# Pair attention over image rows: keys in three blocks of 64, and one shape of TensorE tile for projections and attention

**Trace summary.** How to read it: one execution, slowest core, us unless ns; L and a number is a source line. 1 busy time by engine, 2 the same in 40 slices (tenths; PEclk the granted TensorE clock), 3 DMA queues, 4 the chain that set the end, 5 groups by cost and what they waited for, 6 DMA issues and landing times.

```text
span 647.6 us, 34834 instructions
## 1 busy us (share of the span) xinstructions
PE 602.3 (93%) x14162; PEld 419.6 (65%) x14162; DVE 528.2 (82%) x799; ACT 510.4 (79%) x1026; POOL 398.0 (61%) x347
## 2 busy tenths in 40 slices
PE   5768499989999999999999999999999999999994
PEld 4543276656767677767677767677776777676763
DVE  4777368868888888888888888888888888888895
ACT  4659487867888888888888888888888888888882
POOL 5728146655666666666666666666666666666663
PEclk9978699989999999999999999999999999999998
DMA  9900112222222222222222222222222222222211
GB/s 271 321 20 3 44 33 58 70 52 75 65 64 66 73 73 69 64 67 67 73 73 71 58 65 73 73 72 66 64 66 73 73 70 64 67 67 73 73 52 42
DMA packets 56835, 47.94 MB, mean 74 GB/s; under 512 B 7200, under 2 KB 56800, under 8 KB 56800
## 3 DMA queue, kind: packets, MB, share of 16 engines
q1 hardware_dynamic: 56800, 47.48, 27.3%
HBM read 19.14 MB, written 9.44 MB: 44 GB/s over the span
## 4 chain that ended last, share of the span: by engine, by line
PE 82%; SPq 4%; DMA 4%; DVE 4%; issue 3%; ACT 3%; POOL 0%; DVEq 0%; ACTq 0%; POOLq 0%
PE ps L875 19%; PE ps L835 19%; PE ps L861 13%; PE ps L883 11%; PE ps L899 8%; PE ps L852 6%; PE ps L844 5%; DMA x_dup<-x_all 3%; SPq L291 2%; DVE x_all L601 1%; ACT x_sq L441 1%; DMA x_all<-in_x 1%; SPq L292 1%; PE ps L733 1%; ACT x_all L400 1%
## 5 line engine op out<-in xcount | busy, mean ns | idle before, releaser
L369 POOL TENSOR_TENSOR prob<-prob,ebias 128x768 f32<-128x768 f32 x192 | 271.3, 1413 | 210.5 <-ACT prob L486 210.5
L672 DVE RECIPROCAL rec<-den 128x192 f32<-128x192 f32 x192 | 257.4, 1342 | 0.1
L653 DVE SCALAR_TENSOR_TENSOR prob<-ps,mask_f,bias 128x768 f32<-128x768 f32 x192 | 153.8, 801 | 21.3 <-PE ps L835 19.9
L835 PE MATMUL ps<-qk 32*64 32x192 f32 (+1 forms) x3072 | 148.0, 350 | 1.1 <-DVE prob L653 1.1
L492 ACT ACTIVATE prob<-prob 128x768 f32<-128x768 f32 x192 | 133.9, 698 | 10.6 <-DVE prob L653 4.7
L486 ACT ACTIVATE prob<-ps 128x768 f32<-128x768 f32 x192 | 126.4, 658 | 1.7 <-PE ps L835 1.0
L835 PEld LDWEIGHTS ps<-qk 32*64 32x64 f32 (+1 forms) x3072 | 85.6, 158 | 43.3 <-issue 30.2
L665 DVE SCALAR_TENSOR_TENSOR den<-e_gate,ps 128x192 f32<-128x192 f32 x192 | 61.9, 352 | 56.1 <-PE ps L883 56.0
L861 PE MATMUL ps<-x_dup,w_qk 64*128 64x384 f32 x384 | 90.3, 547 | 12.6 <-DMA x_dup<-x_all 5.9
L875 PE MATMUL ps<-prob,v_keys 128*32 128x192 f32 x1536 | 100.2, 331 | 0.9 <-ACT v_keys L472 0.9
L362 POOL TENSOR_TENSOR o_gated<-o_sb,rec 128x384 f32<-128x384 f32 x96 | 96.6, 1007 | 5.4 <-DVE rec L672 5.4
(11 more groups left out here) (107 smaller groups left out, 564.0 us busy)
## 6 DMA issues: line engine op xcount, KB each, us to landing
x_dup<-x_all SPq DMA_DIRECT2D x192, 96.0 KB, 2.1
x_all<-in_x SPq DMA_DIRECT2D x12, 768.0 KB, 7.0
x_nat<-in_x SPq DMA_DIRECT2D x96, 96.0 KB, 1.9
out<-o_out SPq DMA_DIRECT2D x96, 96.0 KB, 1.7
wv_in<-in_L_conv_w_v SPq DMA_DIRECT2D x2, 32.0 KB, 5.9
wg_in<-in_L_conv_w_g SPq DMA_DIRECT2D x2, 32.0 KB, 6.0
wq_sb<-in_L_conv_w_q SPq DMA_DIRECT2D x1, 32.0 KB, 6.3
wk_sb<-in_L_conv_w_k SPq DMA_DIRECT2D x1, 32.0 KB, 5.4
```

The lines of the kernel that those rows point to most:

```text
L369: pool.tensor_tensor(tile, tile, table, ALU.mult).then_inc(p_high, 1)
L653: dve.scalar_tensor_tensor(out=probs_of(par, heads, part), in0=scored(heads, part), scalar=mask_f[:, part:part + 1], in1=table, op0=ALU.mu ...
L672: dve.reciprocal(rec[:, par, r, :], den[:, r, :]).then_inc(rec_ok, 1)
L835: last = pe.matmul(dst, qk[rows, par, 1, r, keys], qk[rows, par, 0, r, :], start=True, stop=True, tile_position=(E * h, at))
```

**Old kernel.**

| | before |
|---|---|
| median of 3 runs | 646.84 us (646.24 to 648.14) |
| profiled execution, its own time | 649.44 us |
| span of the profile | 647.6 us |
| PE busy (matmul) | 602.3 us, 93%, 14162 instructions |
| PEld busy (weight load) | 419.6 us, 65% |
| DVE (VectorE) busy | 528.2 us, 82% |
| ACT (ScalarE) busy | 510.4 us, 79% |
| POOL (GpSimd) busy | 398.0 us, 61% |
| chain that ended last | PE 82% of the span |

**Computes.**

```python
xn = _gn(x)                                        # (1, 192, 192, 64), 32 groups
bias = jnp.einsum('bijd,dh->bhij', xn, w_b)
q, k, v = (jnp.einsum('brnd,dhe->brhne', xn, w.reshape(64, 4, 32)) for w in (w_q, w_k, w_v))
scores = jnp.einsum('brhie,brhje->brhij', q, k) * scale + bias[:, None]
scores = jnp.where(mask[:, None, None, None, :], scores, -1e9)
o = jnp.einsum('brhij,brhje->brhie', jax.nn.softmax(scores, axis=-1), v)
gates = jax.nn.sigmoid(xn @ w_g + b_g)
out = x + (o.transpose(0, 1, 3, 2, 4).reshape(1, 192, 192, 128) * gates) @ w_o
```

**Modification.** All keys lie in three blocks of 64, with one row of the pair on each half of the partitions. A pair's scores are one stage of 24 matmuls on 32x64 tiles, computed two pairs ahead into banks 0 to 5, three blocks of a head to one and a half banks. The projections of queries, keys, gate and values and the whole attention are matmuls on 64x32 tiles; the output projection stays on 128x32. Queries and keys are projected into banks 2 and 3, gate and values into 4 and 5, so they share banks with the scores and wait until those have been read. The queries and keys in SBUF have one buffer in place of two. The values of a pair are copied in one instruction of 384 columns in place of two of 256. The bias tables are built as three full blocks, and their rows are copied by VectorE in place of ScalarE.

```diff
+        QK_BANK, GV_BANK, O_BANK = 2, 4, 6
+        SIX_BANKS = ((2, 0, 1), (3, 4, 5))
         qk_ps = bank[:, QK_BANK:QK_BANK + 2, 0:UW]
+        gate_ps = bank[:, GV_BANK:GV_BANK + 2, 0:N]
+        v_ps = bank[:, GV_BANK:GV_BANK + 2, N:N + HE + HE // 2]
...
+        def block_ps(h, c):
+
+            b = h % 2 * CHUNKS + c
+            return bank[:, SIX_BANKS[h // 2][b // 2], N * (b % 2):N * (b % 2 + 1)]
...
+                def qk_copy(q):
                     act.wait_ge(qk_mm, q + 1)
-                    after(act, s_mm[1], q - 1)
-                    act.activation(qk[:, par, :, :, :].rearrange("p a r n -> p a (r n)"), qk_ps, ACT.Copy).then_inc(qk_ok, 1)
+                    after(act, s_mm[1], q)
+                    act.activation(qk[:, :, :, :].rearrange("p a r n -> p a (r n)"), qk_ps, ACT.Copy).then_inc(qk_ok, 1)
...
+                def values(q, par):
+
+                    after(act, pv_mm, q - 1)
+                    act.activation(v_keys[:, par, :, :], v_ps, ACT.Copy).then_inc(v_ok, 1)
...
+                    if runs(p + 2) and not guard:
+                        probs_bare(p + 2, par, 0)
+                        probs_bare(p + 2, par, 1)
+                        probs_low(p + 2, par, 0)
+                    if runs(p + 3):
+                        qk_copy(p + 3)
+                    if runs(p + 2):
+                        gates(p + 2, par)
+                        values(p + 2, par)
...
+                def scores(q, par, part):
+
+                    dve.wait_ge(s_mm[part], q + 1)
+                    after(dve, pv_mm, q - 1)
+                    dve.tensor_tensor(six_in_banks(probs_of(par, LOW), part), scored(LOW, part),
+                                      six_in_banks(bias[:, 0:H // 2, :, :], part), ALU.add).then_inc(s_ok[part], 1)
...
+                            scores(p + 2, par, 0)
+                            scores(p + 2, par, 1)
+                    if runs(p - 2):
+                        residual(p - 2, par)
+                    if runs(p):
+                        reciprocals(p, par, 0)
+                        reciprocals(p, par, 1)
...
             def products(guard):
-                def score(p, par, part):
-                    if part == 0:
-                        pe.wait_ge(qk_ok, p + 1)
-                        after(pe, out_ok, p - 3)
-                    before = p if part == 0 else p + 1
-                    after(pe, s_ok[1 - part], before)
+                def apart(q):
+
+                    if not isinstance(q, int):
+                        pe.nop(nofuse=True)
+
+                def score(q):
+                    pe.wait_ge(qk_ok, q + 1)
+                    after(pe, v_ok, q)
+                    after(pe, s_ok[1], q)
+                    for c in range(CHUNKS):
+                        if c == 2:
+                            pe.wait_ge(s_first, q + 1)
+                        for h in range(H):
+                            for r in range(2):
+                                rows, half = slice(E * h, E * (h + 1)), slice(KC * r, KC * (r + 1))
+                                last = pe.matmul(block_ps(h, c)[half, :], qk[rows, 1, r, KC * c:KC * (c + 1)], qk[rows, 0, r, :],
+                                                 start=True, stop=True, tile_position=(E * h, KC * r))
+                        last.then_inc(s_mm[c - 1] if c > 0 else s_first, 1)
+
+                def project_qk(q, four):
+                    pe.wait_ge(dup_in[four], 8 * (q - four) + 32)
+                    after(pe, s_ok[0], q)
                     if not guard:
-                        after(pe, e_ok[1 - part], before)
-                    for r in range(2):
+                        after(pe, e_ok[0], q)
+                    apart(q)
+                    for a in range(2):
+                        rows = slice(C * a, C * (a + 1))
                         for h in range(H):
-                            rows = slice(E * h, E * (h + 1))
-                            if part == 0:
-                                dst, keys, at = bank[:, h, N * r:N * (r + 1)], slice(0, P), 0
-                            else:
-                                dst, keys, at = bank[JB * r:JB * (r + 1), h, 0:N], slice(P, N), JB * r
-                            last = pe.matmul(dst, qk[rows, par, 1, r, keys], qk[rows, par, 0, r, :],
-                                             start=True, stop=True, tile_position=(E * h, at))
-                    last.then_inc(s_mm[part], 1)
-
-                def gate(p, four):
-                    after(pe, oc_ok, 2 * p)
-                    after(pe, den_ok, 2 * p)
+                            cols = slice(h * E, (h + 1) * E)
+                            last = pe.matmul(qk_ps[cols, a, :], w_qk[rows, cols], x_dup[rows, four, :, :].rearrange("p r n -> p (r n)"),
+                                             start=True, stop=True, tile_position=(C * a, h * E))
+                    last.then_inc(qk_mm, 1)
+
+                def gate(q, four):
+                    if guard:
+                        pe.wait_ge(s_ok[1], q + 1)
+                    else:
+                        pe.wait_ge(e_ok[1], q + 1)
+                    apart(q)
                     for r in range(2):
                         rows = slice(C * r, C * (r + 1))
-                        pe.matmul(gate_ps[:, r, :], wg_in[rows, :], x_dup[rows, four, r, :],
-                                  start=True, stop=True, tile_position=(C * r, 0))
-
-                def project_v(p, four):
-                    pixels = x_dup[:, four, :, :].rearrange("p r n -> p (r n)")
-                    for part, starts in enumerate(((0, N), (P, N + JB))):
-                        for r in range(2):
-                            rows = slice(C * r, C * (r + 1))
-                            last = pe.matmul(v_ps[:, r, HE * part:HE * (part + 1)], pixels[rows, starts[r]:starts[r] + P],
-                                             wv_in[rows, :], start=True, stop=True, tile_position=(C * r, 0))
+                        for h in range(H):
+                            cols = slice(h * E, (h + 1) * E)
+                            pe.matmul(gate_ps[cols, r, :], wg_in[rows, cols], x_dup[rows, four, r, :],
+                                      start=True, stop=True, tile_position=(C * r, h * E))
+
+                def project_v(q, four):
+                    for c, width in ((None, HE), (2, HE // 2)):
+                        for a in range(2):
+                            rows = slice(C * a, C * (a + 1))
+                            at, first = (0, 0) if c is None else (HE, a * width)
+                            for quarter in range(P // E):
+                                r, keys = quarter // 2, KC * (a if c is None else c) + E * (quarter % 2)
+                                last = pe.matmul(v_ps[E * quarter:E * (quarter + 1), a, at:at + width], x_dup[rows, four, r, keys:keys + E],
+                                                 wv_in[rows, first:first + width], start=True, stop=True, tile_position=(C * a, E * quarter))
                     last.then_inc(v_mm, 1)
 
-                def project_qk(q, four):
-                    pe.wait_ge(dup_in[four], 8 * (q - four) + 32)
-                    after(pe, qk_ok, q)
-                    for a in range(2):
-                        rows = slice(C * a, C * (a + 1))
-                        last = pe.matmul(qk_ps[:, a, :], w_qk[rows, :], x_dup[rows, four, :, :].rearrange("p r n -> p (r n)"),
-                                         start=True, stop=True, tile_position=(C * a, 0))
-                    last.then_inc(qk_mm, 1)
+                def values_of(par, c, h):
+
+                    a, at = (c, E * h) if c < 2 else (h // 2, HE + E * (h % 2))
+                    return v_keys[:, par, a, at:at + E]
 
                 def attend(q, par):
                     pe.wait_ge(p_low, q + 1 if guard else 2 * q + 2)
                     if not guard:
                         pe.wait_ge(p_high, 2 * q + 2)
-                    for r in range(2):
-                        pe.wait_ge(v_ok, 2 * q + r + 1)
-                        for dst in (o_ps[r], sum_ps[r]):
-                            first = dst is o_ps[r]
-                            for h in range(H):
-                                cols = slice(h * E, (h + 1) * E)
-                                pe.matmul(dst[cols, :], v_keys[:, par, r, cols] if first else ones_e[:, :],
-                                          prob[:, par, h, r, :],
-                                          start=first, stop=False, tile_position=(0, h * E), skip_group_check=True)
+                    pe.wait_ge(v_ok, q + 1)
+                    after(pe, oc_ok, 2 * q)
+                    after(pe, den_ok, 2 * q)
+                    after(pe, out_ok, q - 2)
+                    apart(q)
                     for values in (True, False):
-                        for r in range(2):
-                            keys = slice(JB * r, JB * (r + 1))
-                            for h in range(H):
```

(150 more changed lines are left out.)

182 lines of the change are left out of this document (69 added, 113 removed).

**Forecast.** The prediction took TensorE as the bound: 5.28 us a pair, 0.44 less, saves 42 us over 96 pairs, from 646.84 to 604.6 us. Waits add 5 us, giving 610 us, range 598 to 634.

**Outcome.** The kernel now needs 35.1% more time.

The changed kernel takes 876.21 us (866.1 to 879.05), against 647.49 us for the kernel before in the same comparison: a ratio of 1.351, with a 95% interval of 1.346 to 1.357. Lines of the page of the kernel after, in the order of its parts: span; busy engines; slices of TensorE and its clock; the queues of DMA; the chain that ended last.

What follows compares the result with a forecast made beforehand.

Steps and rivals of the forecast that it cites:

- a sum by TensorE's stages: One pair on TensorE afterwards: projections 1.40, attention 2.21, scores 1.21, output projection 0.46, together 5.28 us.
- The strongest contrary case: Projections reusing score banks wait for VectorE's add and ScalarE's exponentials: 5.93 us a pair, about 667 us; chance of slower 0.08.
- the projections' waits for the score banks: TensorE waits for score banks to be emptied before the next projections; ScalarE 0.65 us late a pair gives about 667 us.
- twice as many small matmuls: In the slower case, named beside ScalarE's lateness at the score banks: a pair takes 5.93 us, the kernel about 667 us.
- the gain of 0.44 us a pair: On TensorE's path, fewer changes of tile shape save 0.44 us a pair, 42 us over 96 pairs.
- attention: Attention on TensorE for one pair: six stages of 0.35 us and one change of shape, 2.21 us.
- scores: Score stages on TensorE for one pair: one stage of 0.51 us and two of 0.35, 1.21 us.
- The projections: Projections on TensorE: 1.61 us before, less about 0.1 for fewer value columns and 0.1 for the missing shape change, 1.40.
- The output projection: Output projection on TensorE for one pair, taken from starts in the profile before: 0.46 us.
- VectorE would be the near limit: VectorE's work unchanged at 4.98 us a pair, within 0.3 us of the new period; waits cost 0.05 us a pair.

**Why the prediction was wrong.**

The prediction was 610 us, from a sum by TensorE's stages that gave 5.28 us for a pair of rows in place of 5.72. The kernel takes 876.2 us. The step that failed first is the one under the whole sum: a pair takes as long as its stages, one after another. The time to bring TensorE its instructions stood in it at nothing.

**The main cause: TensorE's loop no longer stays loaded, and its code is fetched again in every iteration.** The change cuts matmuls into smaller ones, 120 for a pair in place of 72, and each runs as four instructions. Written out over four pairs the loop grows from about 1,190 instructions to 1,975. In the profile of before, the code queue brought 22 packets of 16.4 KB in the whole run; after the change 214, nine in each further iteration. From 165 to 600 us 117 of them come, one in 3.7 us, while TensorE executes 12,476 matmul instructions, at 240 for a pair 8.4 us for one. For 82 of these 435 us it stands still with no wait that the profile shows, at the loop's head and in mid stage, and in mid stage the gaps move on from pair to pair by ten matmul instructions, about what two packets hold more than a pair. With nothing changed but an announcement of the branch back at the head of the loop, no code comes in the loop at all, the same stretch holds 18,126 matmul instructions, 5.76 us a pair, and the kernel takes 670.5 us: 206 of the 229 us are back. The reverse was shown too: the old kernel, with TensorE's loop written out over eight pairs in place of four and not one matmul altered, rises from 648.5 to 758.7 us, with 139 packets.

**The strongest contrary case named the wrong gap.** The prediction held that a slower time would come from the projections' waits for the score banks, at about 667 us, and it mentioned "twice as many small matmuls" only as work for the engine, not as code that must be there. With the waits all kept and the projections alone put back to wide tiles (100 matmuls a pair, 1,655 instructions in the loop) the kernel took 650.1 us, the same as before within its interval. The waits on shared banks were no cost.

**Even with the code in place the gain of 0.44 us a pair was not there.** In the kernel with the announced branch, an undisturbed pair takes 5.59 us, not 5.28. Of the terms of the sum, attention came out at 2.11 us (2.21 forecast, change of shape included) and scores at 1.23 (1.21). The projections were forecast at 1.40 us, the 1.61 us of before less 0.1 for fewer value columns and 0.1 for a missing change of shape. They took 1.70: queries and keys 0.67 and gate 0.33, together 0.07 less than before (0.75 and 0.32), but the values 0.70 where they had taken 0.54 (306.96 to 307.50 us in the kernel before, where the scores follow):

```profile
306.96 0.61 PE L852 MATMUL ps<-wv_in,x_dup 64*128 64x128 f32 x8
307.50 0.93 PE L835 MATMUL ps<-qk 32*128 32x192 f32 x16
```

The values are 16 matmuls in place of 4, 64 instructions in place of 16. So the saving was put on the one part of the projections that became dearer; that its number of instructions is the reason, and not its tiles, is argued. The output projection took 0.55 us in place of 0.46. The 0.46 was read where the next stage, the attention of before, stands on the same 128x32 tiles; after the change the next stage is on 64x32 tiles, and this change of shape was left out of the sum. At the 0.11 us by which a stage of eight matmuls is longer ahead of a change (0.46 against 0.35) it would account for the 0.09.

**And the loop's head takes that back.** Once in four pairs the first pair is 0.6 us longer, so four take 22.99 us, 5.75 each: the old period of 5.72 us. The change, with its code in place, saves 0.13 us on most pairs and nothing on the average. The forecast that VectorE would be the near limit was not tested, since TensorE never came down to it: VectorE is busy 4.78 of 5.59 us in such a pair, and not the 4.98 us that the prediction took over as unchanged (130.09 of 150 us are 4.96 of 5.72).

**The last 22 us** (670.5 against 648.5 us) lie outside the steady loop. In the profiles, 667.1 and 647.6 us long, the loop first returns to its head at 169.97 us in place of 156.86, 13 us later; from there to its last return it takes 436.9 us in place of 435.7; and from there to the end 60.3 us in place of 55.1. The first pairs and the last six are straight code, and each of their instructions is loaded once. At the start they take 6.4 to 8.2 us each in the kernel with the announced branch, where the kernel before takes 5.6 to 6.7 for most of them; and after the loop's exit TensorE stands still for 2.46 us in mid stage, with no semaphore to wait for. At one packet in 3.7 us and 1.9 packets for a pair a pair of straight code takes 7.1 us, by estimate, which fits the same limit. That this explains all 22 us was argued from the traces and not tried.

**What stays open** is why eight packets were not enough. Placing the loop so that it fills exactly eight gave no gain (890.8 us, 215 packets), and a loop of 1,655 instructions, seven or eight packets, stayed loaded without help. Nine loads for eight packets of loop, and none once the branch is announced, fit a reader that runs one packet past the loop's end and pushes out its head; no run showed that by itself. The old kernel's loop over eight pairs does not fit it as simply: its 2,383 instructions are 9.3 packets, and about twelve come in each of its nine further iterations, by an estimate from 139 packets less some 31 for one pass through its program. The Trainium skill (Runtime: NRT & Kernel Launch, Instruction fetch mechanics) gives TensorE 128 KiB, "512 / 2048 instructions" for other engines and for it, refilled in blocks of 16 KiB, with purely sequential prefetch. By that rule a loop of 1,975 instructions just fits in the eight blocks, with 73 instructions to spare and no block for reading ahead; here it was loaded again all the same; the packets of 16.4 KB agree, and so do the loops of 1,190 and 1,655 that stayed.

**What to carry to other kernels.**

Count the instructions of an engine's loop body, waits and the fourfold float32 matmuls included, before cutting matmuls into smaller tiles: here 1,655 stayed loaded and 1,975 did not, and the second cost 2.6 us in each pair of 5.8. The signs on the page are the packets of the instruction queue (22 against 214) and gaps named issue in mid stage; if they are there, announce the branch back, or make the loop body shorter. The first took this kernel from 876 to 671 us; of the second, wider tiles for the projections were tried, and a loop over fewer pairs was not. A stage of many short matmuls costs more than its columns say: the values took 0.70 us as 64 instructions on 64x32 tiles and 0.49 us as 32 on 64x64 tiles, and the output projection 0.55 us with 64, some 9 to 15 ns for an instruction.

**What was not expected of the hardware.**

After a gap at the head of the loop TensorE also runs at the lower of its two clock levels for a while. Windows of the kernel after (same columns as above; the clock is the third number from the end):

```profile
373.00:377.60 4.60, 0.83 (x48) 0.48 (x32) 4.16 (x5) 1.61 (x3) 3.12 (x3) 0.80 0.18 48
377.60:380.50 2.90, 2.81 (x64) 1.70 (x65) 0.00 (x0) 0.81 (x1) 0.63 (x1) 0.50 0.30 71
380.50:382.50 2.00, 1.98 (x56) 1.60 (x64) 0.00 (x0) 1.69 (x3) 0.00 (x0) 0.50 0.03 8
382.50:390.00 7.50, 7.34 (x328) 5.59 (x312) 5.23 (x9) 5.07 (x10) 3.80 (x3) 1.00 0.21 56
```

TensorE was almost idle up to 377.6 us; then the granted clock is 0.50, 1.2 GHz, for 4.9 us, and the projection of queries and keys takes 1.25 us (377.68 to 378.93) in place of 0.67 (385.38 to 386.05). A gap in the code therefore costs more than its length. In the kernel with the announced branch the clock stays at 1.00 from 300 to 450 us.

A single announced branch removed all 180 repeated packets of code, where it had been expected to remove only the gap at the head. And in the changed kernel code arrives at about 4.4 GB/s (16.4 KB in 3.7 us), while at 5.76 us a pair TensorE uses up a packet in about 3.0 us (1,975 instructions, 7.7 packets, in four pairs). Whether 3.7 us is the least that a packet takes was not tested.
